# Four products and the gate of layer 0 moved into the attention units, last update in two halves

**Trace summary.** One profiled execution on the slowest core, in us unless ns is written; L12 is line 12 of the kernel. 1 busy time (PEld: TensorE's weight loads), 2 busy tenths in 40 slices (PEclk: granted clock), 3 DMA queues, 4 the chain that ended last, 5 costly groups with the idle time before them and its releaser, 6 DMA issues.

```text
span 217.8 us, 4176 instructions; the slowest of 8 cores (214.8 to 217.8 us)
## 1 busy us (share of the span) xinstructions
PE 201.1 (92%) x1609; PEld 106.9 (49%) x1609; DVE 153.2 (70%) x272; ACT 126.7 (58%) x192; POOL 54.1 (25%) x63
## 2 busy tenths in 40 slices
PE   7699887999999978999999899999798989999994
PEld 5455443434444434555665345557564444554441
DVE  3888889515775999977686999999868885232311
ACT  3778885635887586678589564779773361110110
POOL 4369991990000100100242100005590100000000
PEclk9999998579999999999999999999999999999999
DMA  5776333242677244450521344865364700100001
GB/s 127 261 212 183 126 98 101 68 139 87 200 207 256 93 117 114 175 193 5 185 63 44 98 144 144 256 229 156 136 189 145 235 14 0 50 3 0 0 0 48
DMA packets 9499, 26.67 MB, mean 122 GB/s; under 512 B 2422, under 2 KB 2806, under 8 KB 9480
## 3 DMA queue, kind: packets, MB, share of 16 engines
q1 hardware_dynamic: 9048, 26.37, 38.1%
q10 hardware_dynamic: 432, 0.04, 0.1%
HBM read 25.88 MB, written 0.52 MB: 121 GB/s over the span
## 4 chain that ended last, share of the span: by engine, by line
PE 62%; DVE 20%; issue 9%; POOL 3%; ACT 2%; DMA 1%; POOLq 0%; DVEq 0%; ACTq 0%
PE pM L1392 29%; PE pM L1382 7%; PE pO L1392 7%; DVE acc L963 4%; DVE w_big L797 3%; PE pT L1431 3%; POOL p_lo L429 3%; PE pR L1269 2%; PE pO L1338 2%; DVE qst L833 2%; DVE qst L841 2%; PE pO L1521 2%; PE pT L1256 2%; DMA x<-in_x 1%; PE pM L1453 1%
## 5 line engine op out<-in xcount | busy, mean ns | idle before, releaser
L1392 PE MATMUL pM<-w_big,hid 128*128 128x512 f16 x360 | 88.8, 387 | 0.5 <-ACT y L597 0.3
L1392 PEld LDWEIGHTS pM<-w_big,hid 128*128 128x128 f16 x360 | 33.5, 99 | 36.6 <-issue 5.5
L508 ACT ACTIVATE w_big<-stage 128x1024 f16<-128x1024 f32 x32 | 33.6, 1053 | 2.2 <-DMA stage<-in_weights 2.2
L797 DVE SCALAR_TENSOR_TENSOR w_big<-stage,w_big 128x1024 f16<-128x1024 f32 x24 | 30.1, 1261 | 2.3 <-ACT w_big L508 2.2
L833 DVE TENSOR_REDUCE qst<-pR 128x2 f16<-128x512 f32 x32 | 21.8, 692 | 9.7 <-PE pR L1269 9.5
L429 POOL TENSOR_TENSOR p_lo<-p,p_hi 128x512 f16<-128x512 f32 x12 | 15.8, 1329 | 42.7 <-ACT p L567 42.7
L558 ACT ACTIVATE p<-pK 128x512 f32<-128x512 f32 x32 | 18.8, 598 | 5.7 <-PE pK L1281 5.6
L412 POOL TENSOR_TENSOR rstd<-mean_var,minus_half 128x1 f32<-128x1 f32 x8 | 4.5, 557 | 62.9 <-DVE mean_var L786 62.9
L635 ACT ACTIVATE y<-pM 128x512 f32<-128x512 f32 x8 | 4.8, 604 | 21.9 <-PE pM L1392 20.4
L423 POOL TENSOR_TENSOR w_big<-stage,w_big 128x1024 f16<-128x1024 f32 x8 | 17.0, 2129 | 0.7
L998 DVE SCALAR_TENSOR_TENSOR y<-y,pM 128x512 f32<-128x512 f32 x8 | 5.5, 684 | 12.2 <-ACT y L635 12.2
(11 more groups left out here) (175 smaller groups left out, 366.5 us busy)
## 6 DMA issues: line engine op xcount, KB each, us to landing
stage<-in_weights SPq DMA_DIRECT2D x47, 512.0 KB, 3.7
x<-in_x SPq DMA_DIRECT2D x2, 256.0 KB, 3.6
out<-x SPq DMA_DIRECT2D x2, 256.0 KB, 2.0
sel<-in_sel SPq DMA_DIRECT2D x1, 320.0 KB, 8.6
ctx<-in_ctx SPq DMA_DIRECT2D x1, 128.0 KB, 3.1
ident<-in_ident SPq DMA_DIRECT2D x1, 64.0 KB, 7.9
ident<-in_ident ACTq DMA_DIRECT2D x1, 32.0 KB, 4.0
big_ident<-in_big_ident SPq DMA_DIRECT2D x1, 32.0 KB, 6.9
```

Of the source, the lines that this page charges most:

```text
L508: act.activation(weight_half(n, 0), stage[:, n % W_SLOTS], ACT.Copy, scale=W_SCALE).then_inc(w_hi_ok, 1)
L797: dve.scalar_tensor_tensor(weight_half(n, 1), stage[:, n % W_SLOTS], W_SCALE, weight_half(n, 0), ALU.mult, ALU.subtract).then_inc(w_ok[n % ...
L1392: ins = pe.matmul(to[:, 0:w.shape[-1]], cols[:, p, k, :], w[:, q, k, :], start=(first and k == 0 and i == 0), stop=(last and k == KC - 1 a ...
```

**Old kernel.**

| what | us |
|---|---|
| median of 2 runs | 220.76 (219.71 and 221.8) |
| the profiled execution, its own time | 219.82 |
| its span, slowest core (core 5) | 217.8 |
| spans of the eight cores | 214.8 to 217.8 |
| busy on core 5: TensorE, VectorE, ScalarE, GpSimd | 201.1, 153.2, 126.7, 54.1 |
| chain that ended last: TensorE, VectorE | 62%, 20% of the span |
| second part of the first gates on VectorE (six short operations), from 71.59 to 72.71 | 1.1 |
| one weight split on VectorE, one on ScalarE | 1.22, 1.05 |
| low part of one key product on VectorE, high part on ScalarE | 0.68, 0.59 |
| the chain's last weighted sum on VectorE ends at | 82.24 |

**Task.**

```python
x = x + tanh(g_xattn[0]) * L0_xattn(layernorm(x), ctx, ctx)
x = x + tanh(g_ffn[0])   * L0_ffn(layernorm(x), router_w, router_b, expert_w, expert_b, out_w, out_b)
x = x + tanh(g_xattn[1]) * L1_xattn(layernorm(x), ctx, Wq, Wkv, Wout)   # kv = ctx @ Wkv.T; k, v = split(kv)
x = x + tanh(g_ffn[1])   * L1_ffn(layernorm(x), w_gate_up, w_down)
```

**Modification.** The weights of the key and value products are the first of the list, not the fifteenth. The four products are made in units 2, 3, 4 and 6, in the ordinary product banks, and ScalarE copies each to a new f32 tile `kv_raw`; the high and low parts of the operands are made from that tile in units 11 to 13. The first gates' two parts stand in units 12 and 14 on VectorE. One more weight split is done by GpSimd, and the splits around the end of the units are shifted by one. The accumulation begins ahead of the division of the last attention group, and the turns of the keys stand earlier and between other products. The last update of the second row tile is made in two halves of 256 columns, each stored by its own transfer.

```diff
--- before.py
+++ after.py
@@ -52,7 +52,7 @@
 
 BIAS_OUT, BIAS_ROUTER, BIAS_ROWS, BIAS_LOW = 8, 9, 10, 32
 Y_SLOTS, EARLY_Y = 8, 4
-KV_AT = 14
+KV_AT = 0
 
 WEIGHTS = [(m, h) for m in [("expert", e) for e in range(NE)] + ["out", "q", "wout"]
            + [(k, m) for m in range(FM) for k in ("gate", "up")] + [("down", m) for m in range(FM)] for h in range(2)]
@@ -62,7 +62,7 @@
 
 FIRST_EXPERT = 10
 RAW0 = 4
-M_ORDER = ([("keys0", 0), ("keys0", 1), ("ctx",), ("o0", 0), ("o0", 1), ("hid", 2), ("route", 0), ("expert", 0, 0),
+M_ORDER = ([("keys0", 0), ("keys0", 1), ("ctx",), ("k", 0), ("k", 1), ("v", 0), ("o0", 0), ("v", 1), ("o0", 1), ("hid", 2), ("route", 0), ("expert", 0, 0),
             ("expert", 0, 1), ("expert", 0, 2), ("o0", 2), ("expert", 0, 3), ("expert", 0, 4), ("expert", 0, 5),
             ("o0", 3), ("expert", 0, 6), ("expert", 0, 7), ("route", 1),
             ("expert", 1, 0), ("mix", 0), ("expert", 1, 1), ("expert", 1, 2),
@@ -73,7 +73,7 @@
            + [(k, 1, m) for m in range(FM) for k in ("gate", "up")])
 M_AT = {name: n for n, name in enumerate(M_ORDER)}
 KV_ORDER = [("k", 0), ("k", 1), ("v", 0), ("v", 1)]
-KV_TURN = {name: n for n, name in enumerate(KV_ORDER)}
+KV_UNIT = {('k', 0): 2, ('k', 1): 3, ('v', 0): 4, ('v', 1): 6}
 
 PAIRS0 = range(-2, UNITS0 - 1)
 T_ORDER = [("qq", i) for i in PAIRS0]
@@ -151,6 +151,8 @@
     w_big = sb("w_big", [P, NE, 2, KC, E], F16)
     kst1 = sb("kst1", [P, ST, H1, P], F16)
     w_kv = sb("w_kv", [P, 2, 2, E], F16)
+    with ExitStack() as early:
+        kv_raw = sb("kv_raw", [P, 2 * ST, E], F32, early)
     w_out, w_q, w_wout = (sb(n, [P, 2, KC, E], F16) for n in ("w_out", "w_q", "w_wout"))
 
     cx = sb("cx", [P, 2, ST, L], F16)
@@ -238,7 +240,7 @@
     q0_const, qhi_ok, qlo_ok, qdup_ok = sem("q0_const"), sem("qhi_ok"), sem("qlo_ok"), sem("qdup_ok")
     t_done, t_out, t_half = sem("t_done"), sem("t_out"), sem("t_half")
     m_done, m_out = sem("m_done"), [sem(f"m{k}_out") for k in range(2)]
-    kv_done, kv_out = sem("kv_done"), sem("kv_out")
+    kv_out = sem("kv_out")
     kt_done, kt_out = sem("kt_done"), sem("kt_out")
     r_done, max_ok = sem("r_done"), sem("max_ok")
     k_done, exp_done, plo_ok = sem("k_done"), sem("exp_done"), sem("plo_ok")
@@ -256,6 +258,7 @@
     th_ok, sent = sem("th_ok"), sem("sent")
     down_done, down_added = sem("down_done"), sem("down_added")
 
+    KV_SCALE = {"k": K1_SCALE / (W_SCALE * K0_SCALE), "v": V1_SCALE / (W_SCALE * K0_SCALE)}
     GATE_STEPS, GATE_SECOND, LIFT = 12, 6, 2.0 ** 100
     ROWS_ORDER = [("hid", 2)] + [t for t in T_ORDER if t[0] in ("hid", "mix", "att", "h")]
     ROWS_AT = {name: n for n, name in enumerate(ROWS_ORDER)}
@@ -266,9 +269,6 @@
         return pMT[M_AT[name] % 2]
 
     def bank(name):
-        if name in KV_TURN:
-            n = KV_TURN[name]
-            return pR[n][:, :, :].rearrange("p a t -> p (a t)") if n < 2 else pK[n - 2]
         return pM[M_AT[name] % 2]
 
     def product_read(engine, name):
@@ -286,7 +286,7 @@
 
         return bank(name)[:, :].rearrange("p (k t) -> p k t", t=P) if name not in T_AT else pT32[:, :, :]
 
-    POOL_LO = {0, 1, 2, 3, 4, 5, 6, 7}
+    POOL_LO = {0, 1, 2, 3, 4, 5, 6, 7, 8}
     POOL_LO_AT = {n: k for k, n in enumerate(sorted(POOL_LO))}
 
     HIGHS, LOWS = {}, {}
@@ -302,19 +302,16 @@
         low_at(where, *ns)
 
     high_at("start", 0, 1)
-    for i, n in ((11, 7), (12, 8), (13, 9), (14, 11), (15, 13)):
+    for i, n in ((11, 8), (12, 9), (13, 10), (14, 12), (15, 14)):
         high_at(("first", i), n)
-    for i, n in ((1, 2), (3, 3), (6, 4), (8, 5), (10, 6), (13, 10), (14, 12), ):
+    for i, n in ((1, 2), (3, 3), (6, 4), (8, 5), (9, 6), (10, 7), (13, 11), (14, 13)):
         high_at(("second", i), n)
-    for i, n in ((13, 8), (14, 10), (15, 12)):
+    for i, n in ((13, 9), (14, 11), (15, 13)):
         low_at(("first", i), n)
-    for i, n in ((13, 9), (14, 11), (15, 13)):
+    for i, n in ((13, 10), (14, 12), (15, 14)):
         low_at(("second", i), n)
-    both_at("units", 14)
-    high_at("gates", 15)
-    high_at("gelu", 16)
-    low_at("gates", 15)
-    low_at("gelu", 16)
+    both_at("units", 15)
+    both_at("gates", 16)
     both_at(("expert", 0, 7), 17)
     both_at(("hid", 3), 18)
     high_at(("mix", 0), 19, 20)
@@ -355,6 +352,8 @@
         if name[0] in ("gate", "up"):
             e = 2 * name[1] + (name[0] == "up")
             engine.wait_ge(m_done, M_AT["expert", 1, e] + 1)
+        if name == "out":
+            engine.wait_ge(kv_out, len(KV_ORDER))
         if name == ("down", 0):
             engine.wait_ge(m_done, M_AT["mix", 1] + 1)
         if name == ("down", 1):
@@ -398,10 +397,13 @@
                         sp.dma_start(bias_raw[row + BIAS_ROUTER:row + BIAS_ROUTER + 1, 0:NE],
                                      a["L0_ffn_router_b"].rearrange("(a n) -> a n", a=1)).then_inc(bias_in, 16)
             out_t = out_d.rearrange("(s p) e -> s p e", p=P)
-            for st in range(ST):
-                sp.wait_ge(down_added, st + 1)
-                sp.dma_start(out_t[st], x[:, st, :]).then_inc(sent, 16)
-            sp.wait_ge(sent, 16 * ST)
+            sp.wait_ge(down_added, 1)
+            sp.dma_start(out_t[0], x[:, 0, :]).then_inc(sent, 16)
+            for k in range(2):
+                part = slice(E // 2 * k, E // 2 * (k + 1))
+                sp.wait_ge(down_added, k + 2)
+                sp.dma_start(out_t[1][:, part], x[:, 1, part]).then_inc(sent, 16)
+            sp.wait_ge(sent, 16 * (ST + 1))
 
         @block.gpsimd
         def _(pool):
@@ -476,11 +478,11 @@
             for n in range(3):
                 split(n)
             low_bias()
-            for n in range(3, 5):
+            for n in range(3, 6):
                 split(n)
             deviation(2)
             pool.wait_ge(xn_ok, ST + 1)
-            for n in range(5, 8):
+            for n in range(6, 9):
                 split(n)
             pool.memset(kst1[:, :, :, 3 * D1:], 1.0).then_inc(kst1_const, 1)
             pool.memset(vst1[:, :, :, 0, D1:], 1.0)
@@ -615,17 +617,30 @@
                 act.wait_ge(gate_chain, st * GATE_STEPS + GATE_SECOND)
                 act.activation(tanh_d[:, :], best[:, 0:1], ACT.Tanh, bias=best[:, 2:3]).then_inc(tanh_ok, 1)
 
-            def product_high(name, dst, scale, ok):
-                if name in KV_TURN:
-                    act.wait_ge(kv_done, KV_TURN[name] + 1)
-                else:
-                    act.wait_ge(m_done, M_AT[name] + 1)
-                act.activation(dst, bank(name)[:, :].rearrange("p (h d) -> p h d", d=D1), ACT.Copy,
-                               scale=scale).then_inc(ok, 1)
+            def kv_copy(name):
+                act.wait_ge(m_done, M_AT[name] + 1)
+                act.activation(kv_raw[:, KV_ORDER.index(name), :], bank(name)[:, :], ACT.Copy,
+                               scale=KV_SCALE[name[0]]).then_inc(m_out[M_AT[name] % 2], 1)
+
+            def keys_high(c):
+
+                if c == 0:
+                    product_read(act, ("k", 1))
+                act.activation(kst1[:, c, :, 0:D1], kv_raw[:, c, :].rearrange("p (h d) -> p h d", d=D1),
+                               ACT.Copy).then_inc(kst1_hi, 1)
+
+            def values_high(c):
+
+                if c == 0:
+                    product_read(act, ("v", 1))
+                act.activation(vst1[:, c, :, 0, 0:D1], kv_raw[:, ST + c, :].rearrange("p (h d) -> p h d", d=D1),
+                               ACT.Copy).then_inc(vst1_hi, 1)
 
             def q1_high(st):
                 act.wait_ge(q1_const, st + 1)
-                product_high(("q", st), q1[:, st, :, 0:D1], Q1_SCALE / (X_SCALE * W_SCALE), q1_hi)
+                act.wait_ge(m_done, M_AT["q", st] + 1)
+                act.activation(q1[:, st, :, 0:D1], bank(("q", st))[:, :].rearrange("p (h d) -> p h d", d=D1), ACT.Copy,
+                               scale=Q1_SCALE / (X_SCALE * W_SCALE)).then_inc(q1_hi, 1)
 
             def gate_tanh(st, m):
                 k = FM * st + m
@@ -649,8 +664,18 @@
             q0_high(1)
             splits("start")
             for i in range(UNITS0):
+                if i == 11:
+                    keys_high(0)
+                if i == 12:
+                    values_high(0)
+                if i == 13:
+                    values_high(1)
+                if i == 13:
+                    half_difference(0)
                 exps(i, 0)
                 splits("first", i)
+                if i == 11:
+                    keys_high(1)
                 if i in (4, 8, 12):
                     o0_out(i // GROUP0 - 1)
                 exps(i, 1)
@@ -666,44 +691,44 @@
                     hid_out(2)
                 if FIRST_EXPERT < i <= FIRST_EXPERT + RAW0:
                     raw_out(0, i - FIRST_EXPERT - 1)
+                if i == 2:
+                    kv_copy(("k", 0))
+                if i == 4:
+                    kv_copy(("k", 1))
+                if i == 5:
+                    kv_copy(("v", 0))
```

(118 more changed lines are left out.)

**After the run.** New time over old: 0.9939, so faster.

| | before | after |
|---|---|---|
| median, us | 219.58 (23 runs, from 218.65) | 218.11 (24 runs, from 217.66) |
| ratio, 95% interval | | 0.9939 (0.9918 to 0.996) |
| profiled execution, its own time | 219.82 | 218.28 |
| span of the slowest core | 217.8 | 216.2 |
| mean of the eight cores' spans | 216.3 | 215.4 |

The change makes the kernel 0.6% faster by the ratio, 1.3 us (the two medians are 1.47 us apart). The comparison was made beside new runs of the kernel before, which took 219.58 us in the median, not the 220.76 us of the two runs that the prediction started from.

The account below looks back on a forecast made before the run. Behind the units TensorE was taken as the limit wherever it has what it needs, held up twice by VectorE's accumulation chain. The terms -4.2 + 2.1 - 0.2 = -2.3 us led from 220.8 to about 218.3 us, range 215.3 to 221.0.

Parts of the forecast that it names:

- Step 1: Behind the units: removing the key and value products gains 2.7 us, plus about 1.5 us of TensorE's waits: 4.2 us.
- Step 2: Early units: four products and four copies go into engines with 2 to 3 us of slack each, costing 1.3 us.
- Step 3: Late units: VectorE and ScalarE each get 2 to 5 us more in front of maxima and exponentials, costing 0.8 us.
- Step 4: Last update and store: two halves of about 0.43 us each, with the second store half as large, gain 0.2 us.
- The warning that the clock could move the time by 2 us: Near 35 to 47 us: the granted clock's drop varies by core and could move the forecast 2 us either way.

**Why the prediction was right, and where its sizes were off.**

The prediction was 218.3 us (215.3 to 221.0), most likely within 2% of the time before; the kernel took 218.11 us, 0.6% less than the kernel before beside it. The direction, and the places where time is won and paid, were right; the size of the gain and the mechanism in the late units were not. The sum of its terms was -2.3 us, which from 220.8 us gives 218.5 and not the 218.3 us that it stated; the measured gain was 1.3 us against 219.58 us. That the times nearly agree is luck in part: the start was 1.2 us too high, and the gain about 1 us too large.

**The main cause of the measured gain** is the shorter stretch behind the attention units, where the four products no longer stand on TensorE, nor the gates on VectorE. From the units' last weighing (the last product of exponentials and values) to the turn of the mixed rows (TensorE transposes the sum of the experts) the kernel took 15.74 us before and 13.33 us after, and to the first turn of layer 1's queries another 16.68 and 15.72 us: 3.3 us in all. With twelve matmuls that nothing reads put back at the places of the four products it lost 1.69 us of that, and the whole gain of the kernel with it (1.0014 of the time before). With the first gates put back behind the units, and with them the first weighted sum, it lost 1.26 us (0.9979 of the time before, with 1 inside the interval); the other 2.1 us stayed. The two losses need not add up, so the about 0.4 us that is left for the weight split given to GpSimd and the new order of key turns and sums, which were not tried alone, is an estimate. Moving the gates without the products gave only 0.50 us: TensorE still waited 0.79 us for VectorE ahead of the router product and 0.91 us ahead of the turn.

**Step 1, the credit of 4.2 us behind the units, was too large.** It measured 3.3 us. I had taken all 2.7 us of the products and 1.5 of the nearly 2 us that TensorE waited for VectorE (0.92 us ahead of the router product, 0.91 us ahead of the turn of the mixed rows). TensorE's other matmuls between the ends of the stretch are the same before and after, and the twelve of the products are worth 2.6 us there; so only about 0.7 us of waiting went, where 1.5 us were credited. The two waits are gone, but others came in their place: 0.32 us for a weight split of VectorE's ahead of an expert's second half, 0.29 us for ScalarE at the first product behind the turn of the mixed rows, and 0.42 us at the first turn of the queries. When twelve matmuls are put back they fill some of these, and so cost 1.69 us and not 2.6.

**Step 2, 1.3 us for the early units, was right in size, and TensorE's share of the cause is shown.** The four products stand in units 2 to 6 now. The stretch from the first weighing to the first turn of normalised rows went from 20.6 to 22.05 us, 1.45 us for 2.6 us of matmuls. Made twice, the same products cost another 2.55 us with no copy more: TensorE, busy 17.38 of 18 us there, has no slack left in these units. The share of ScalarE's four copies and of the splits moved by a unit in the 1.45 us was not measured apart.

**Step 3, 0.8 us for the late units, was right in the mean (0.76 us) and wrong in its mechanism.** I expected more work on VectorE and ScalarE to delay maxima and exponentials. The work itself is little of the cost: what costs is a copy on VectorE that is held up by GpSimd, and only on cores that keep the full clock. Before, two cores had the full 2.4 GHz through that part and took 25.2 us, and those that fell to 1.2 GHz for a while took 25.7 to 28.3 us. After, all eight take 27.1 to 27.5 us, whichever clock they had: 2.2 us more on a full-clock core, nothing on a core with a granted clock of 0.72 near 35 to 47 us (27.0 to 27.5 us before). On core 1 after the change, at the full clock, VectorE's key copy took 3.85 us, where it takes 0.28 us with GpSimd idle. POOL is GpSimd, DVE VectorE and PE TensorE's matmuls; L425 is a weight split of GpSimd's, L487 to L437 its clears:

```profile
47.73 2.44 POOL L425 TENSOR_TENSOR w_big<-stage,w_big 128x1024 f16<-128x1024 f32 x1
...
48.11 3.85 DVE L957 COPY kst<-kst 128x512 f16<-128x512 f16 x1
...
50.11 0.95 POOL L487 MEMSET kst<- 128x1024 f16 x1
...
51.12 0.69 POOL L437 MEMSET qst<- 128x512 f16 x1
...
52.34 0.28 PE L1307 MATMUL pR<-kT,qT 48*128 48x256 f16 x1 [2.07 <-DVE qT L845]
```

The copy ends at 51.96, just behind the last of GpSimd's clears (51.81), and the queries' copy for the next scores stands behind it on VectorE: TensorE waits 2.07 us. With the first gates put back behind the units, the cores of one execution differed in this copy. Three at the full clock had a copy of 3.85 us and took 27.4 us for the late units. On two others at the full clock GpSimd's clears did not hold it as long:

```profile
47.67 2.22 DVE L956 COPY kst<-kst 128x512 f16<-128x512 f16 x1
...
49.67 1.10 POOL L487 MEMSET kst<- 128x1024 f16 x1
...
50.27 0.28 PE L1304 MATMUL pR<-kT,qT 48*128 48x256 f16 x1 [0.44 <-DVE qT L844]
```

Here the copy ended at 49.89, just behind the subtraction (49.73), and the first clear took 1.10 us in place of 0.95. TensorE waited 0.44 us, and the late units took 25.76 us: 1.63 us less for a copy that was 1.63 us shorter. On the other one the copy took 3.10 us and the late units 26.65 us. With the key and value parts one step later, the copies took 0.28 to 1.3 us and full-clock cores 25.4 to 26.2 us, but the kernel was as fast as with the change (0.9929 beside 0.9939). In each of its seven runs the slowest core was one with a dropped clock (0.976 to 0.984 over the whole span). The Trainium skill, SBUF — State Buffer, section Who interferes with whom, says that VectorE and GpSimd take a pair of ports as an exclusive lock: a VectorE copy in a two-port mode and a GpSimd instruction block one another for the whole instruction. This trace agrees for the copy of 2.2 us, which ended 0.15 us behind the subtraction that it met. The 3.85 us go beyond one instruction: that copy was held through the subtraction and the four clears behind it.

The mean over the cores hides who gains. In 26 executions of the kernel before, cores with a mean granted clock of 0.997 or more had spans of 214.6 us in the mean and those at 0.985 or less 217.0 us; in 25 of the kernel after, both took 215.1 to 215.2 us. The change costs a full-clock core 0.5 us and gives 1.9 us to one whose clock drops, and the kernel's time is that of the slowest core, which in all 26 was one with a dropped clock.

**Step 4, 0.2 us for the last store, measured 0.13 us.** From TensorE's last matmul to the end of the span the cores took 3.29 us in the mean before and 3.16 us after. The two halves of the update take 0.88 us together where the whole took 0.75 us, and the two stores land in 1.8 us where the whole took 2.0 us.

**Not foreseen:** the first weighing starts 0.28 us later in the mean, by late starts of 18.4 to 19.0 us on three cores (before, one core, at 18.7 us). On core 4, the slowest after the change, the chain of waits goes there through the first weight half, 7.89 us on its way. In the five traces with the key and value weights first, 3, 0, 2, 3 and 3 of eight cores started at 18.4 us or later; in the two with the old order of weights it was one core each. That hints at a part of the change in it, but no run tried the order of the weights alone, so it stays open. **The warning that the clock could move the time by 2 us** was sound: single cores before differed by 3.2 us in the late units.

**What to carry to other kernels.**

Work taken from TensorE's order counts only once the engine that TensorE waits for next has been relieved as well; here the gates alone gave 0.50 us, while with the products moved they were worth 1.26 us and the products 1.69 us. Work put into a stretch with 2 us of idle TensorE time in pieces cost 56% of its length the first time and 98% the second, so look at how much of the idle time a first move has already used. If the metric is the slowest core, compare the cores that set it: a saving on cores that are not the slowest, such as the 1.2 us of the operand parts made one step later, does not show. Before moving a short VectorE copy between SBUF tiles, look at what GpSimd does at that moment, and on every core, since cores with another clock meet it at another place.

**What the runs showed of the hardware.**

- A copy of 128x512 f16 within SBUF on VectorE took 0.28 us with GpSimd idle, 2.2 us when it started 0.37 us into a GpSimd subtraction of 2.44 us, and 3.85 us when four clears of GpSimd's followed the subtraction directly: it was held until all of them were done, not only the one that ran when it started. This is the usual case and not a rule: of 18 copies that met the subtraction with the clears behind it, in all traces of the changed order, 16 took 3.84 to 3.86 us, one got in behind the first clear (3.10 us) and one behind the subtraction (2.22 us). A mere clear holds it too: started beside the clears alone, the copy took 1.31 us. VectorE's subtraction with two SBUF inputs took 0.68 us alone and 0.72 to 2.26 us beside GpSimd's work, and GpSimd's own subtraction 2.44 instead of 2.13 us.
- Cores of the same execution, with the same program, had the granted clock at 1.00 or down to 0.57 in the mean between 35 and 47 us, and so 25.2 to 28.3 us for the same late units. The wait of 2.07 us cost full-clock cores 2.2 us and those at 0.72 in this window nothing. It is not free whenever the clock falls: with the twelve unread matmuls, two cores were at 1.00 until 53 us and at 0.66 from 53 to 58 us, and took 28.97 us for the late units, 1.5 us more than the full-clock cores beside them.
